# Attention block with a linear feed-forward on eight cores: the output sums and the feed-forward taken from one product with [Wo, Wo M], and a new table of the order of work

## The chip, the cores and the metric

One Trainium2 chip, eight cores (two dies of four). Four batches of 1024 tokens; two cores share a batch, and each works on 512 of its tokens as queries and on all 1024 as keys. There is no traffic between cores. The metric is the device time of the slowest core, in microseconds, as the median of several executions. An execution is some 2 us longer than the span from its slowest core's first to its last instruction.

## What is computed

For x of shape (4, 1024, 128), with 16 heads of 8 dimensions:

```
x = x + attention(layernorm(x)) @ Wo + bo      # causal softmax, rotary on q and k, q k v from one weight
x = x + real(ifft(fft(layernorm(x)) @ W)) + bf # over the feature axis: a linear map of 128 features
```

The layernorms have no weights of their own (eps 1e-5). Since the Fourier transforms are linear, the feed-forward is one real 128x128 matrix M, which the kernel computes from W and tables of cosines and sines: `feed_forward(y) = y M + bf`.

## The kernel before, in words

**The parts.** The heads go in four groups of four. For each group the scores are computed twice. First come the maxima: 9 "max" units a group (36 in all) fill a pair of PSUM banks with scores of queries by keys (`max_scores`, L715 and the mask L724), and VectorE reduces them (`take_max`, L1145). The maxima are cut into three bf16 parts on GpSimd (`cut_max`, L561 to L564), turned on TensorE (`turn_rows`, L734), copied by ScalarE (L1026) and sent by SyncE's queue (L491) into three rows of `q`. Then the scores come a second time, keys by queries, with the maximum already subtracted by these rows (`turned_scores`, L749 and L761; 40 "scores" items of two banks), ScalarE takes their exponentials (`weights_out`, L1003), and 40 "values" steps multiply them with the values and a column of ones (`values`, L779, float32). A group's outputs are copied (L992), turned (`turn_outputs`, L788) and divided by the sums (`normalize`, L1159 and L1160).

**The order.** It is written by hand in `TABLE`: a string with one letter for each item (M max, R rows, S scores, V values, T turned outputs, v, k, f for projection, selection and feed-forward weights, w for a matmul that only keeps TensorE busy). TensorE, ScalarE and VectorE each walk through this list and do their share of each item, so the table sets the order on all three. GpSimd goes through the eight sets of maxima in order (`for g, n in SETS`, L568 on), each when VectorE has it.

**The feed-forward's weights** are made under way: four matmuls with the tables (`ffn_transform`, L675), a copy, two matmuls (`ffn_matrix`, L681 and L682), a copy to `mffn` (L985). The row of the value bias (L688) goes to the bias `bo` on VectorE (L1170), and GpSimd adds `bo` to the core's own rows of x (L572), which stands behind the second set of maxima there. The first "values" step shares a bank with these and waits for `bias_ready`.

**The end.** The last group goes in two halves of 256 queries. For each: ScalarE copies the outputs (L1034), TensorE turns them (`turn_last`, L801), VectorE divides, TensorE turns `attn` (L878), ScalarE copies it to `aT` (L1039), and TensorE sums in one bank x (a product of `xo` with the identity, `residual`, L808) and `aT` with Wo (L884). VectorE takes mean and variance (L1187, L1190), ScalarE the root (L1044), VectorE the reciprocal (L1196). The normalized rows `yn` are formed (L1049 on ScalarE for one half, L1206 on VectorE for the other), turned (L902), copied (L1055) and multiplied with M into the same bank (L906). VectorE adds `bf` (L1211), and two DMAs store the halves (L521). Between these TensorE does six matmuls on zeros (`LAST_WARM`). The root needs another ScalarE table than the exponential; it is loaded behind the first half's copy (L914).

Of the kernel before, what the change touches and what calls it, by code (L numbers as in the profile page):

```python
# [11 lines left out]
P = 128  # L12
# [13 lines left out]
PARTS = 3  # L26
# [107 lines left out]

def half_tiles(half):
    return range(LAST_HALVES[half].start // P, LAST_HALVES[half].stop // P)
# [28 lines left out]
def value_banks(g, n):  # L165
# [11 lines left out]
KINDS = {"M": "max", "R": "rows", "S": "scores", "V": "values", "T": "turned outputs", "v": "project", "k": "select", "f": "feed"}  # L177
COUNTS = {"M": [len(u) for u in UNITS], "R": [len(sets) for sets in SETS_OF], "S": [len(i) for i in SCORE_ITEMS],
          "V": [len(steps) for steps in STEPS_OF], "T": [1] * (HG - 1), "v": [2], "k": [PARTS], "f": [4]}


def _order():
    left = {letter: [(KINDS[letter], g, n) for g, count in enumerate(COUNTS[letter]) for n in range(count)] for letter in KINDS}
    out = []
    for letter in TABLE.replace(" ", ""):
# [5 lines left out]
        if what == "values" and g < HG - 1 and n == len(STEPS_OF[g]) - 1:  # L191
# [8 lines left out]
S_AT = {w: n for n, w in enumerate(x for kind, g, n in ORDER if kind in ("rows", "scores")  # L200
                                   for x in ([(kind, g, n)] if kind == "rows" else [(kind, g, b) for b in SCORE_ITEMS[g][n]]))}
# [11 lines left out]
def _banks():  # L213
# [3 lines left out]
    for at, (what, g, n) in enumerate(ORDER):  # L217
# [10 lines left out]
        elif what in ("rows", "scores"):  # L228
            uses = [(what, g, n)] if what == "rows" else [(what, g, b) for b in SCORE_ITEMS[g][n]]
# [10 lines left out]
    return bank, after, near, far, s_before  # L240


BANK_OF, FREE_AFTER, NEAR, FAR, S_BEFORE_LATE = _banks()
# [5 lines left out]
LAST_WARM = 1, 2, 3  # L249


def build(nc, x_keys, x_own, first_in, sel_in, late_in_, bias_in, rope_in_, identb_in, mask_k, mask_q, ones_in, k_scr, q_scr, out):
    with ExitStack() as ctx:
# [26 lines left out]
        mffn = sb("mffn", [P, D])  # L280
# [31 lines left out]
        yn = sb("yn", [P, QT, D])  # L312
        ynT = sb("ynT", [P, NQ])
# [3 lines left out]
        shift3 = sb("shift3", [P, 2])  # L317
# [13 lines left out]
        SUM_BANK = [NEAR, FAR]  # L331
        TURNED = Y_BANK = [S_BANK[0], S_BANK[1]]
        A_BANK = [NEAR + 1, FAR + 1]
# [57 lines left out]
        own_biased = sem("own_biased")  # L391
        ring_filled = sem("ring_filled")
# [15 lines left out]
        shift3_done = sem("shift3_done")  # L408
        yn0_done = sem("yn0_done")
        yn1_done = sem("yn1_done")  # L410
        y_turned = sem("y_turned")
        ynT_done = sem("ynT_done")
        ffn_done = sem("ffn_done")
# [111 lines left out]
        def _(pool):  # L525
# [17 lines left out]

            steps = [0]
# [21 lines left out]
            for g, n in SETS:  # L566
                cut_max(g, n)
                if (g, n) == (0, 1):  # L568
# [7 lines left out]
        def _(pe):  # L576
# [94 lines left out]
            def ffn_transform(i):  # L671
                pe.wait_ge(late_done, 48)
                weights, tables = ((wr, wi), (wi, wr))[i], ((dc, dsn), (dc, dns))[i]
# [10 lines left out]
            def values_bias():  # L684
# [3 lines left out]
                pe.matmul(ps[:, fb, 3 * D:4 * D], bvw[:], wo, start=True, stop=True, skip_group_check=True).then_inc(bias_row, 1)  # L688
# [47 lines left out]
            key_halves = [slice(0, QB), slice(QB, P)]  # L736

# [57 lines left out]
            def turn_last(half):  # L795

                pe.wait_ge(s_read, len(S_AT))
                pe.wait_ge(ring_read, len(RING_AT))
                pe.wait_ge(oraw_last, half + 1)
                for j, at in tiles(half):  # L800
                    mm = pe.transpose(ps[:, TURNED[half], at], oraw[:, (HG - 1) % 2, j * P:(j + 1) * P], ident)  # L801
                mm.then_inc(last_turned, 1)

            def residual(half):

                pe.wait_ge(own_biased, 1)
                for j, at in tiles(half):
                    pe.matmul(ps[:, SUM_BANK[half], at], ident, xo[:, j, :], start=(j % 2 == 0), stop=False, skip_group_check=True)  # L808
# [5 lines left out]
            for at, (what, g, n) in enumerate(ORDER):  # L814
# [50 lines left out]
                elif what == "values":  # L865
                    if (g, n) == (0, 0):

                        pe.wait_ge(bias_ready, 1)
                    values(g, n)
                    if (g, n) == (HG - 1, len(STEPS_OF[HG - 1]) - 2):  # L870
                        turn_last(0)
# [431 lines left out]
```

## Time and profile before

| | us |
|---|---|
| median of 3 runs | 96.02 (95.93 to 98.18) |
| the profiled execution | 96.84 |
| its slowest core, first to last instruction | 94.8 (core 7) |
| spans of its eight cores | 92.4 to 94.8 |
| PE busy | 82.9 (87%) |
| DVE busy | 64.8 (68%) |
| ACT busy | 62.2 (66%) |
| POOL busy | 18.4 (19%) |

The profile is of one execution; its times count from the slowest core's first instruction. PE is TensorE, PEld its weight loads, DVE VectorE, ACT ScalarE, POOL GpSimd, SPq SyncE's queue. A busy share is an average over stages: the first 30 us load and project, up to about 70 us VectorE reduces maxima while TensorE does both kinds of scores, then there are scores, exponentials and values alone, and from about 84 us on the end. In an answer by order of time the first number of a row is its start, the second its length; "x8" is the count of records. A float32 matmul shows as two records. The releaser in brackets is what ended the idle time before a row. Rows named below are of core 7 unless a group says otherwise.

### The profile page before, as it was taken

Reading aid. Unit: us, or ns where it says so; the run is one execution under the profiler, and the core shown is the slowest. Engines: PE = TensorE matmul, PEld = TensorE weight load, DVE = VectorE, ACT = ScalarE, POOL = GpSimd, SP = SyncE. Lnnn points to the kernel's source line nnn. Section 1 sums busy time; section 2 is a strip of 40 time slices with the busy share of each in tenths; the row PEclk is TensorE's granted clock in tenths of the full one; section 3 lists DMA queues with packets and bytes.
Section 4 is the critical chain, followed back from the end, with each engine's and each line's share of the span. In section 5 each row is a group of like instructions: output and inputs, shape, how many; then the busy total and the mean of one; then the engine's idle time right before and its main releaser. Section 6 shows DMA issues by size and latency. Waiting matters only on the chain.

```text
span 94.8 us, 3378 instructions; the slowest of 8 cores (92.4 to 94.8 us)
## 1 busy us (share of the span) xinstructions
PE 82.9 (87%) x1439; PEld 45.2 (48%) x1439; DVE 64.8 (68%) x120; ACT 62.2 (66%) x125; POOL 18.4 (19%) x49
## 2 busy tenths in 40 slices
PE   4995999999988992799989899999999999999660
PEld 1312423563356640354555455445556566767240
DVE  3986298999999799377898989998750100214730
ACT  5036846875532740576877986899689999992610
POOL 7960018036300713000300033000320000000000
PEclk9999999999999999958999999999999999999999
DMA  0979996654452332331000000000000000000012
GB/s 21 227 242 280 209 233 189 191 154 118 109 168 76 110 103 70 121 119 67 3 8 8 0 7 1 1 0 7 3 10 0 10 0 7 7 0 0 0 43 68
DMA packets 7259, 7.08 MB, mean 75 GB/s; under 512 B 1410, under 2 KB 5698, under 8 KB 7246
## 3 DMA queue, kind: packets, MB, share of 16 engines
q1 hardware_dynamic: 7246, 6.88, 25.7%
q8 instruction: 11, 0.18, 0.8%
q14 instruction: 2, 0.02, 0.2%
HBM read 4.80 MB, written 2.03 MB: 72 GB/s over the span
## 4 chain that ended last, share of the span: by engine, by line
PE 52%; DMA 17%; ACT 11%; DVE 7%; SPq 6%; issue 3%; DVEq 0%
PE ps L779 18%; PE ps L749 13%; DMA q<-rows_out 8%; ACT pr L1003 6%; PE ps L715 5%; DMA xk<-in_x_keys 5%; DMA q_scr<-qparts 5%; PE ps L761 2%; PE ps L605 2%; PE ps L788 2%; SPq L480 2%; SPq L474 2%; PE ps L906 2%; SPq L484 2%; ACT xn L926 1%
## 5 line engine op out<-in xcount | busy, mean ns | idle before, releaser
L1145 DVE TENSOR_REDUCE negm<-ps 128x2 f32<-128x1024 f32 (+3 forms) x48 | 43.1, 952 | 4.8 <-PE ps L715 2.1
L1003 ACT ACTIVATE pr<-ps 128x512 f32<-128x512 f32 (+2 forms) x66 | 38.2, 637 | 10.6 <-PE ps L749 5.5
L779 PE MATMUL ps<-pr,vpad 128*32 128x256 f32 (+3 forms) x384 | 22.0, 337 | 0.2 <-issue 0.2
L749 PE MATMUL ps<-q,kb 51*64 51x256 bf16 (+7 forms) x384 | 15.7, 255 | 4.1 <-DMA q<-rows_out 2.4
L715 PE MATMUL ps<-kb,q 64*64 64x512 bf16 (+3 forms) x200 | 15.9, 341 | 0.5 <-DVE negm L1145 0.4
L749 PEld LDWEIGHTS ps<-q,kb 51*64 51x64 bf16 (+1 forms) x384 | 8.8, 107 | 10.7 <-issue 3.6
L779 PEld LDWEIGHTS ps<-pr,vpad 128*32 128x32 f32 x384 | 9.4, 110 | 6.1 <-issue 1.8
L1159 DVE RECIPROCAL rden<-ps 128x16 f32<-128x16 f32 (+1 forms) x5 | 1.2, 238 | 14.2 <-PE ps L788 12.0
L581 PE MATMUL ps<-warm 128*128 128x512 bf16 x26 | 9.4, 481 | 1.3 <-DVE warm L1082 1.2
L715 PEld LDWEIGHTS ps<-kb,q 64*64 64x64 bf16 x200 | 5.8, 108 | 8.7 <-issue 6.0
L561 POOL CAST mcut<-negm 128x8 bf16<-128x8 f32 x8 | 1.5, 189 | 39.2 <-DVE negm L1153 31.4
L724 PE MATMUL ps<-mk,mq 64*64 64x128 bf16 x128 | 6.6, 225 | 0.0
L761 PE MATMUL ps<-mq,mk 64*64 64x128 bf16 (+1 forms) x160 | 6.5, 207 | 0.0
L581 PEld LDWEIGHTS ps<-warm 128*128 128x128 bf16 x26 | 2.7, 114 | 5.7 <-issue 2.5
L539 POOL TENSOR_TENSOR krest<-kprod,kparts 128x256 f32<-128x256 f32 x4 | 2.6, 669 | 11.5 <-ACT kparts L941 11.5
L601 PE MATMUL ps<-xnT,first 128*128 128x512 f32 x8 | 4.1, 618 | 0.0
L724 PEld LDWEIGHTS ps<-mk,mq 64*64 64x64 bf16 x128 | 4.0, 112 | 0.0
L761 PEld LDWEIGHTS ps<-mq,mk 64*64 64x64 bf16 x160 | 3.8, 107 | 0.1
L626 PE MATMUL ps<-kparts,sel 128*64 128x512 bf16 x24 | 3.6, 389 | 0.0
L951 ACT ACTIVATE kb<-ps,first 115x512 bf16<-115x512 f32 x4 | 2.5, 682 | 0.8 <-PE ps L626 0.8
L1084 DVE MEMSET kb<- 128x3072 f32 x1 | 2.6, 2618 | 0.6 <-issue 0.6
L919 ACT ACTIVATE rstd<-mv,eps 128x4 f32<-128x4 f32 x2 | 0.6, 290 | 3.5 <-DVE mv L1074 3.5
(94 smaller groups left out, 93.0 us busy)
## 6 DMA issues: line engine op xcount, KB each, us to landing
kb<-k_scr SPq DMA_DIRECT2D x12, 96.0 KB
rope<-in_rope SPq DMA_DIRECT2D x2, 512.0 KB, 6.9
k_scr<-kparts SPq DMA_DIRECT2D x2, 288.0 KB, 3.7
q<-q_scr SPq DMA_DIRECT2D x6, 96.0 KB
xk<-in_x_keys SPq DMA_DIRECT2D x2, 256.0 KB, 3.8
late<-in_late SPq DMA_DIRECT2D x1, 384.0 KB, 5.1
k_scr<-kparts SPq DMA_DIRECT2D x2, 192.0 KB, 2.9
q_scr<-qparts SPq DMA_DIRECT2D x1, 288.0 KB, 3.1
```

Source lines behind the costliest of these rows:

```text
L539: pool.tensor_tensor(krest[:, half, c], kprod[:, half, 0, c], kparts[:, half, 0, c], ALU.subtract).then_inc(k_rested, 1)
L581: pe.matmul(ps[:, bank, :], warm[:, 0:P], warm[:], start=True, stop=True)
L601: pe.matmul(ps[:, K_BANK[half][j], :], wq[:, 2 + j, :], xnT[:, half * HALF:(half + 1) * HALF], start=True, stop=True).then_inc(k_projected, 1)
L626: mm = pe.matmul(ps[r * HALF_ROWS:(r + 1) * HALF_ROWS, SEL_K_BANK[j], :], sel[:, 1, a, 2 * r + j, SEL_COLUMNS[r]], kparts[:, half, a, :], ...
L715: mm = pe.matmul(ps[j * QB:(j + 1) * QB, bank + r, at:at + n], q[HALF_AT[r], 2 * g + j, x * QB:(x + 1) * QB], kb[HALF_AT[r], c // HALF, 2 ...
L724: mm = pe.matmul(ps[j * QB:(j + 1) * QB, bank + r, at:at + P], mq[mask_rows(r), 0:QB], mk[mask_rows(r), :], start=False, stop=True, skip_g ...
L749: mm = pe.matmul(ps[keys, bank, col:col + q1 - q0], kb[at, kt // HT, 2 * g + j, k0:k0 + QB], q[at, 2 * g + j, q0:q1], start=(col == 0), st ...
L761: mm = pe.matmul(blocks[:, two[0]:two[-1] + 1:max(two[-1] - two[0], 1), :], mk[at, keys], mq[at, 0:len(two) * QB], start=False, stop=True, ...
L779: mm = pe.matmul(ps[VC * e:VC * (e + 1), bank, q0:q1], vpad[:, kt, g * HPG + e, :], pr[:, EXP_AT[g, n] % P_RING, at:at + q1 - q0], start=( ...
L1003: act.activation(pr[:, at:at + len(banks), columns], ps[:, bank:bank + len(banks), columns], ACT.Exp, scale=SCALE).then_inc(s_read, len(ba ...
L1084: dve.memset(kb[:, :, 2:, :].bitcast(F32), 0.0).then_inc(kb_zeroed, 1)
L1145: ins = dve.tensor_reduce(negm[:, g, int(k0 > 0), :, x:x + 1], ps[:, bank:bank + 2, col:col + keys], AX_X, ALU.max, negate=True)
```

## The change

The feed-forward of a layernorm is linear in the sums s: `(s - mean) / std @ M = (s @ M') / std`, where M' is M with the mean taken out. That is had by setting to zero the first row of the cosine table (`centred`), so that nothing of frequency 0 is in M'. Then s and s M' come from one accumulation of 256 columns: the own rows turned (`xoT`) times `wide_in` = [I, M'], and `aT` times `wide_out` = [Wo, Wo M']. The result is `s + bf + (s M') * rstd`. The turning of `yn`, its copies and the product with M are gone from the end, and with them five of six matmuls on zeros. New before it: three copies and a memset on GpSimd, Wo turned (one transpose, one ScalarE copy), the product Wo M' (one matmul, one ScalarE copy), and the item O, which turns the four tiles of own rows once (one ScalarE copy of 512 columns). The item L (the first half's turn of the last outputs) now stands in the table; the first half's `attn` turn and both its own-row products stand ahead of the last values step. The load of the root's table stands behind the first half's `aT` copy. The addition of `bo` on GpSimd stands behind the first set of maxima (`OWN_BIASED_AFTER`). The table of the order is new.

```diff
+OWN_BIASED_AFTER = (0, 0)
 TABLE = (
-    "M Mvk Mkk Mw MwR Mv M Mff MfSf MS MRw MSVw MV MSw MSV MS MSVR MSV MSV MSVR MS MSV MSVV MS MSV MSVVS "
-    "MVR MSV MS MVS MSV MSV MSVV MRS MVSVTRS MVSSSSVVVRSS SVVTVVSSSVVV VSSSVVSTVVVV")
+    "M Mv Mkkk Mw MwR Mv M Mff MfS MfS MR MSV MV MOwwR MSV MS MSVS MS MVS MVS MRVS MVS MVS MVS MVS M "
+    "MSVVS MRV MSV MSV MSVR MSV MS MSVVST MSVR MSSVVSSSVVVR SSSVVTVVSSSV VVSSVSVVVTLS VVV")
...
+            pool.wait_ge(late_done, 48)
+            pool.tensor_copy(centred[:], dc).then_inc(constants_done, 1)
+            pool.tensor_copy(wide_in[:, 0, :], ident).then_inc(constants_done, 1)
+            pool.tensor_copy(wide_out[:, 0, :], wo).then_inc(constants_done, 1)
+            pool.wait_ge(constants_done, 3)
+            pool.memset(centred[0:1, :], 0.0).then_inc(constants_done, 1)
...
             for g, n in SETS:
                 cut_max(g, n)
-                if (g, n) == (0, 1):
+                if (g, n) == OWN_BIASED_AFTER:
                     pool.wait_ge(xo_in, 16)
                     pool.wait_ge(bias_ready, 1)
...
+                if i == 1:
+                    mm = pe.transpose(ps[:, fb, 3 * D:4 * D], wo, ident)
                 mm.then_inc(ffn_a, 1)
...
-                pe.matmul(ps[:, fb, 3 * D:4 * D], bvw[:], wo, start=True, stop=True, skip_group_check=True).then_inc(bias_row, 1)
+                pe.matmul(ps[:, fb, 0:D], woT[:], mffn, start=True, stop=True, skip_group_check=True)
+                pe.matmul(ps[:, fb, D:2 * D], bvw[:], wo, start=True, stop=True, skip_group_check=True).then_inc(bias_row, 1)
...
+            def turn_own():
+                bank = free_bank(("own", 0, 0))
+                pe.wait_ge(own_biased, 1)
+                for j in range(QT):
+                    mm = pe.transpose(ps[:, bank, j * P:(j + 1) * P], xo[:, j, :], ident)
+                mm.then_inc(s_filled, 1)
...
                 for j, at in tiles(half):
-                    pe.matmul(ps[:, SUM_BANK[half], at], ident, xo[:, j, :], start=(j % 2 == 0), stop=False, skip_group_check=True)
+                    pe.matmul(ps[:, SUM_BANK[half], j % 2 * 2 * D:(j % 2 + 1) * 2 * D], xoT[:, j * P:(j + 1) * P],
+                              wide_in[:].rearrange("p w d -> p (w d)"), start=(j % 2 == 0), stop=False, skip_group_check=True)
...
+                    if (g, n) == (HG - 1, len(STEPS_OF[HG - 1]) - 1):
+                        turn_attention(0)
+                        residual(0)
                     values(g, n)
...
-                    mm = pe.matmul(ps[:, SUM_BANK[half], at], aT[:, j * P:(j + 1) * P], wo,
-                                   start=False, stop=True, skip_group_check=True)
+                    mm = pe.matmul(ps[:, SUM_BANK[half], j % 2 * 2 * D:(j % 2 + 1) * 2 * D], aT[:, j * P:(j + 1) * P],
+                                   wide_out[:].rearrange("p w d -> p (w d)"), start=False, stop=True, skip_group_check=True)
...
-            turn_attention(0)
-            residual(0)
             turn_last(1)
             residual(1)
-            keep_warm(LAST_WARM[0], PV_BANK)
             project_attention(0)
             turn_attention(1)
-            keep_warm(LAST_WARM[1], PV_BANK)
+            keep_warm(LAST_WARM, LAST_PV[1])
             project_attention(1)
...
-                    dve.wait_ge(bias_row, 1)
-                    dve.tensor_tensor(bo, bo, ps[:, FFN_BANK, 3 * D:4 * D], ALU.add).then_inc(bias_ready, 1)
+                    dve.wait_ge(w_product_out, 1)
+                    dve.tensor_tensor(bo, bo, ps[:, FFN_BANK, D:2 * D], ALU.add).then_inc(bias_ready, 1)
...
+            turned_out(0)
+            bring_table(ACT.Sqrt)
+            last_out(1)
+            turned_out(1)
...
+                dve.tensor_tensor(sums_biased[:, last_tiles(half), :], sums(half)[:, :, 0, :],
+                                  bf.rearrange("p (o d) -> p o d", o=1).to_broadcast([P, 2, D]), ALU.add)
...
+                for t in half_tiles(half):
+                    ins = dve.scalar_tensor_tensor(out=xo[:, t, :], in0=sums(half)[:, t % 2, 1, :], scalar=rs3[:, t:t + 1],
+                                                   in1=sums_biased[:, t, :], op0=ALU.mult, op1=ALU.add)
+                ins.then_inc(result_done, 1)
```

Three places of the order matter below. On GpSimd, where the first two sets of maxima are cut (the rows of group 0: `ring_read` and `joined` are VectorE's signals that a set of maxima is complete), before:

```order
L564 TENSOR_TENSOR mcut<-mrest,mcut 128x2x4 [waits pool_step]
L561 CAST mcut<-negm 128x2x4 [waits joined]
L562 TENSOR_TENSOR mrest<-negm,mcut 128x2x4 [waits pool_step]
L563 CAST mcut<-mrest 128x2x4 [waits pool_step]
L564 TENSOR_TENSOR mcut<-mrest,mcut 128x2x4 [waits pool_step]
L572 TENSOR_TENSOR xo<-xo,biases 128x512 [waits bias_ready,xo_in]
```

and changed:

```order
L585 TENSOR_TENSOR mcut<-mrest,mcut 128x2x4 [waits pool_step]
L593 TENSOR_TENSOR xo<-xo,biases 128x512 [waits bias_ready,xo_in]
L582 CAST mcut<-negm 128x2x4 [waits joined]
L583 TENSOR_TENSOR mrest<-negm,mcut 128x2x4 [waits pool_step]
L584 CAST mcut<-mrest 128x2x4 [waits pool_step]
L585 TENSOR_TENSOR mcut<-mrest,mcut 128x2x4 [waits pool_step]
```

The addition of the bias, and with it the wait for `bias_ready`, moved ahead of the second cut. On VectorE the instruction that gives `bias_ready` stood right behind the ninth max unit's join; in the changed kernel it stands behind the tenth unit's reduction and waits for a ScalarE copy:

```order
L1185 TENSOR_TENSOR negm<-negm 128x2x4 [waits ring_read]
L1177 TENSOR_REDUCE negm<-ps 128x2 [waits ring_filled]
L1209 TENSOR_TENSOR biases<-biases,ps 128x128 [waits w_product_out]
L1177 TENSOR_REDUCE negm<-ps 128x2 [waits ring_filled]
```

On TensorE, the end from the last scores item on, changed (before, the rows behind the last scores item were the last T, L788, four values steps with `turn_last` ahead of the fourth, and then the end as told above):

```order
L793 MATMUL ps<-mq,mk 64x2x64 x4
L811 MATMUL ps<-pr,vpad 32x256 [waits s_read]
L811 MATMUL ps<-pr,vpad 32x256 x3
L811 MATMUL ps<-pr,vpad 32x192 [waits s_read]
L811 MATMUL ps<-pr,vpad 32x192 x3
L811 MATMUL ps<-pr,vpad 32x64 x4
L849 MATMUL ps<-first,attn 128x128 [waits attn_done]
L849 MATMUL ps<-first,attn 128x128
L843 MATMUL ps<-wide_in,xoT 128x256 [waits s_read]
L843 MATMUL ps<-wide_in,xoT 128x256
L811 MATMUL ps<-pr,vpad 32x128 [waits s_read]
L811 MATMUL ps<-pr,vpad 32x128 x3
```

The last values step now has a turn of `attn` and two products of 256 columns ahead of it.

## Rows read from the trace of the kernel before

**Rows 1.** Cores: span and mean granted TensorE clock of two cores

```profile
core 6: 93.4 us, clock 0.998
core 7: 94.8 us, clock 0.980
```

**Rows 2.** Busy time by stretch: PE, PEld, DVE, ACT, POOL, then granted clock

```profile
62.00:67.00 5.00, 4.92 (x128) 2.68 (x124) 4.74 (x8) 4.28 (x9) 0.39 (x2) 1.00 0.02 4
72.00:77.00 5.00, 4.94 (x128) 3.23 (x121) 0.55 (x2) 4.74 (x8) 0.00 (x0) 1.00 0.02 5
```

**Rows 3.** Chain that ended last, in order of time: start, length, piece

```profile
60.38 0.37 ACT pr L1003
...
82.28 1.23 PE ps L779 x32
83.50 0.38 PE ps L801 x2
...
84.87 0.45 PE ps L808 x4
```

**Rows 4.** Timeline of the middle: start, length, engine, instructions

```profile
31.03 0.17 DVE L1153 TENSOR_TENSOR negm<-negm 128x8 f32<-128x8 f32 x1
31.26 0.19 POOL L561 CAST mcut<-negm 128x8 bf16<-128x8 f32 x1 [6.25 <-DVE negm L1153]
31.58 0.29 DVE L1170 TENSOR_TENSOR biases<-biases,ps 128x128 f32<-128x128 f32 x1 [0.38 <-PE ps L688]
32.07 0.20 POOL L564 TENSOR_TENSOR mcut<-mrest,mcut 128x8 bf16<-128x8 f32 x1
32.23 1.27 POOL L572 TENSOR_TENSOR xo<-xo,biases 128x512 f32<-128x512 f32 x1
32.67 0.23 PE L734 MATMUL ps<-identb,mcut 128*24 128x128 bf16 x1
38.36 0.41 PE L749 MATMUL ps<-q,kb 64*64 64x256 bf16 x8 [2.19 <-DMA q<-rows_out]
```

**Rows 5.** Busy time by stretch at the fall and rise of the clock

```profile
39.50:40.00 0.50, 0.45 (x12) 0.28 (x16) 0.50 (x1) 0.40 (x2) 0.00 (x0) 0.90 0.38 143
43.00:43.50 0.50, 0.50 (x12) 0.29 (x9) 0.50 (x2) 0.40 (x1) 0.00 (x0) 0.69 0.34 111
```

**Rows 6.** Core 6, timeline and chain: the same scores item, the same turn

```profile
37.52 0.41 PE L749 MATMUL ps<-q,kb 64*64 64x256 bf16 x8 [1.03 <-DMA q<-rows_out]
81.92 0.38 PE ps L801 x2
```

**Rows 7.** Groups of instructions of DVE: busy, mean ns of one, idle before

```profile
L1145 DVE TENSOR_REDUCE negm<-ps 128x2 f32<-128x1024 f32 x24 | 28.6, 1221 | 4.4 <-PE ps L715 2.0 <-PE ps L724 1.7
L1206 DVE TENSOR_SCALAR yn<-ps,mv,rs 128x128 f32<-128x128 f32 x2 | 0.7, 404 | 0.0
```

**Rows 8.** Timeline of the end

```profile
83.15 1.28 ACT L914 ACT_TABLE_LOAD   x1
83.80 0.43 PE L779 MATMUL ps<-pr,vpad 128*32 128x128 f32 x8
84.55 0.36 ACT L1034 COPY oraw<-ps 128x256 f32<-128x256 f32 x1
86.89 0.37 ACT L1039 COPY aT<-ps 128x256 f32<-128x256 f32 x1 [1.62 <-PE ps L878]
87.21 0.25 DVE L1190 BATCH_NORM_AGGREGATE mv<-st 128x2 f32<-128x6 f32 x2
87.32 0.71 PE L884 MATMUL ps<-late,aT 128*128 128x128 f32 x4
88.10 0.49 DVE L1187 BATCH_NORM_STATS2 st<-ps 128x6 f32<-128x128 f32 x2
89.24 0.17 DVE L1196 RECIPROCAL rs<-rs 128x2 f32<-128x2 f32 x1 [0.37 <-ACT rs L1044]
92.11 0.42 DVE L1211 TENSOR_TENSOR xo<-ps,biases 128x256 f32<-128x256 f32 x1 [0.97 <-PE ps L906]
```

More of the change, by code:

```diff
@@ L174 @@
 TABLE = (
-    "M Mvk Mkk Mw MwR Mv M Mff MfSf MS MRw MSVw MV MSw MSV MS MSVR MSV MSV MSVR MS MSV MSVV MS MSV MSVVS "
-    "MVR MSV MS MVS MSV MSV MSVV MRS MVSVTRS MVSSSSVVVRSS SVVTVVSSSVVV VSSSVVSTVVVV")
-KINDS = {"M": "max", "R": "rows", "S": "scores", "V": "values", "T": "turned outputs", "v": "project", "k": "select", "f": "feed"}
+    "M Mv Mkkk Mw MwR Mv M Mff MfS MfS MR MSV MV MOwwR MSV MS MSVS MS MVS MVS MRVS MVS MVS MVS MVS M "
+    "MSVVS MRV MSV MSV MSVR MSV MS MSVVST MSVR MSSVVSSSVVVR SSSVVTVVSSSV VVSSVSVVVTLS VVV")
+KINDS = {"M": "max", "R": "rows", "S": "scores", "V": "values", "T": "turned outputs", "v": "project", "k": "select", "f": "feed",
+         "O": "own", "L": "last"}
 COUNTS = {"M": [len(u) for u in UNITS], "R": [len(sets) for sets in SETS_OF], "S": [len(i) for i in SCORE_ITEMS],
-          "V": [len(steps) for steps in STEPS_OF], "T": [1] * (HG - 1), "v": [2], "k": [PARTS], "f": [4]}
+          "V": [len(steps) for steps in STEPS_OF], "T": [1] * (HG - 1), "v": [2], "k": [PARTS], "f": [4], "O": [1], "L": [1]}
 def _order():
@@ L199 @@
 RING_AT = {w: n for n, w in enumerate(w for w in ORDER if w[0] in ("max", "turned outputs"))}
-S_AT = {w: n for n, w in enumerate(x for kind, g, n in ORDER if kind in ("rows", "scores")
-                                   for x in ([(kind, g, n)] if kind == "rows" else [(kind, g, b) for b in SCORE_ITEMS[g][n]]))}
+S_AT = {w: n for n, w in enumerate(x for kind, g, n in ORDER if kind in ("rows", "own", "scores")
+                                   for x in ([(kind, g, n)] if kind != "scores" else [(kind, g, b) for b in SCORE_ITEMS[g][n]]))}
 S_BANK = [0, 1, 2]
@@ L227, in _banks @@
             ring += 1
-        elif what in ("rows", "scores"):
-            uses = [(what, g, n)] if what == "rows" else [(what, g, b) for b in SCORE_ITEMS[g][n]]
+        elif what == "last":
+            bank[what, g, n], after[what, g, n] = slots.pop(0)
+        elif what in ("rows", "own", "scores"):
+            uses = [(what, g, n)] if what != "scores" else [(what, g, b) for b in SCORE_ITEMS[g][n]]
             if at < LATE_FROM:
@@ L239, in _banks @@
                 slots.append((first, ("s", s)))
-    return bank, after, near, far, s_before
-BANK_OF, FREE_AFTER, NEAR, FAR, S_BEFORE_LATE = _banks()
+    for n, (first, free) in enumerate(slots):
+        bank["tail", 0, n], after["tail", 0, n] = first, free
+    return bank, after, s_before
+BANK_OF, FREE_AFTER, S_BEFORE_LATE = _banks()
 FIRST = 6 * D + 6
@@ L1046, in _ @@
             last_root(0)
-            act.wait_ge(shift3_done, 1)
-            for t in half_tiles(0):
-                ins = act.activation(yn[:, t, :], ps[:, SUM_BANK[0], t % 2 * P:(t % 2 + 1) * P], ACT.Identity, bias=shift3[:, t % 2:t % 2 + 1],
-                                     scale=rs3[:, t:t + 1])
-            ins.then_inc(yn0_done, 1)
             last_root(1)
-            for half in range(2):
-                act.wait_ge(y_turned, half + 1)
-                act.copy(ynT[:, LAST_HALVES[half]], ps[:, Y_BANK[half], 0:2 * P]).then_inc(ynT_done, 1)
         @block.vector
@@ L1174, in _ @@
                     normalize(g, BANK_OF[what, g, n], range(QT)).then_inc(ring_read, 1)
-            def sums(half):
-                return ps[:, SUM_BANK[half], 0:2 * P].rearrange("p (j d) -> p j d", d=D)
-            for half in range(2):
-                dve.wait_ge(last_turned, half + 1)
-                normalize(HG - 1, TURNED[half], half_tiles(half)).then_inc(attn_done, 1)
+                elif what == "last":
+                    last_normalize(0)
             def last_stats(half):
```

121 lines of the change are left out of this document (59 added, 62 removed).

## The prediction

> **What bounds the kernel now.** I read the cores first, then the busy time by stretch, then the chain of waits, then the order of time at the places that the change touches. The cores [rows 1] show that the slowest is slow for two reasons: it waits longer, and its TensorE clock was lower for a while; 1.4 us lie between core 7 and core 6. The stretches [rows 2] show TensorE busy for 4.92 and 4.94 of 5 us in two stages in which VectorE is busy for 4.74 and then 0.55, and ScalarE for 4.28 and 4.74. The busy share of TensorE is not its load, since matmuls overlap; what decides is the chain [rows 3]: its last ScalarE piece is an exponential at 60.38, and from then to the last turn of outputs at 83.50 it never leaves TensorE. So in the last 23 us before the end a matmul more is time more. ScalarE is near its own limit there. Behind 83.50 the chain goes through all engines, one short step after another, to VectorE's last addition, which ends at 92.53 [rows 8]. The profiled execution took 96.84, 2.04 more than its span of 94.8, of which 2.27 lie behind that addition (the store).
>
> **The middle.** Before, VectorE joins the second set of maxima at 31.03, GpSimd cuts it from 31.26 to 32.27, TensorE turns it at 32.67 without a wait, and the scores item that needs these rows starts at 38.36, after 2.19 us in which TensorE stood idle for the transfer [rows 4]. The addition of the bias to the own rows takes GpSimd 1.27 us, behind the cut, and nobody waits for it.
> Changed, it stands ahead of the cut and needs `bias_ready`. The tenth max unit is filled right behind the first scores item, at about 31.5; its reduction is 1.22 us [rows 7], to 32.8 (the copy of Wo M', a ScalarE step behind two exponentials of 0.6 each, is about as late). Then 0.29 for the addition of the bias row, to 33.1, 1.27 on GpSimd, to 34.4, and 1.0 for the cut: 35.4. TensorE comes to its turn of the rows at 32.67 plus 0.2 for the product Wo M', so it stands still for 2.5 us, with everything in the table behind it. The order shows what is queued: max unit, scores, values, max, values, max; the same items took from 32.67 to 36.17 before, 3.5 us with two matmuls on zeros. Now O is there (four float32 records of the kind that took 0.45 in [rows 3], so 0.45), the third rows item (0.16) and one max unit more (0.34): 4.45, so the scores item could start at 39.9. Its rows came 5.7 us after their turn before (38.36 less 32.67) on core 7, and some 0.9 less on core 6, whose item started at 37.52 with the middle otherwise alike [rows 6]; from 35.4 that is 40.2 to 41.1. The transfers that were ahead of them in the queue are then 2.7 us older, so I take 40.2. Against 38.36 this is 1.85 later, of which the max unit and the rows item (0.5) are only moved ahead, and a matmul on zeros behind it is gone (0.3): **+1.0**.
> The wait also costs clock. Behind the 2.19 us without a matmul, core 7's granted clock fell at 39.5 from 2.4 to 1.2 GHz, and was back at about 43.2 [rows 5]. Core 6 waited for 1.03 and kept its clock; from this scores item to the turn of the last outputs it took 44.40 us [rows 6], core 7 45.14 [rows 3, 4]. That is 0.74 for the lower clock. The new wait is as long as the one of core 7, so the profiled execution pays that before and after: **0** against it. But on cores such as core 6 it is new, since this wait hangs on GpSimd and not on a transfer; the spread of the cores should shrink and all should be near the slowest.
>
> **The front.** The three copies of 128 columns on GpSimd are at most 0.3 each (1.27 for 512 columns, [rows 4]), and the memset less; they run in the pause before the first cut, whose rows then wait for SyncE's queue in any case. The turn of Wo and the product with it are 0.2 each on TensorE and two copies on ScalarE, which idles there. If nothing hid them, it would be 0.4. I take **0**; what TensorE does there is in front of its new wait.
>
> **Ahead of the last values step.** The first half's turn of `attn` (half of 0.45) and its two products of 256 columns (two of 128 took 0.45 with their passes [rows 3], so 0.9) came after the last values step and now come ahead of it. TensorE is the chain here, so its last values step, which ended at 84.23 [rows 8], comes later by 1.0 + 0.2 + 0.9, at about **86.35**. From below the 1.1 could cost nothing, if TensorE had gaps; the chain says that it has none.
>
> **The end, from there.** ScalarE copies the first half's `aT` at about 85.4 (0.37, after a turn that ends at 85.0), and behind it stands the load of the root's table: from the load's start to the next copy 1.40 (83.15 to 84.55, [rows 8]). So the copy of the second half's outputs starts at 86.8 and not at 86.35. The step that was 0.3 late before is 0.45 late now. 0.37 for this copy: 87.15. TensorE then does in its own order: turn 0.2, own rows 0.9, the first half's product 0.9, turn of `attn` 0.4: 89.6 (VectorE's division, 0.5, is hidden under them). Copy 0.4: 90.0. The second half's product, 0.9 plus 0.2 to its reader: 91.1. VectorE has meanwhile the first half, from 89.35: 0.49 + 0.25 statistics, 0.42 for the sum with `bf` (the root lies beside it), 0.17 reciprocal, two scaled additions. These have no row; the nearest are 0.40 for 128 columns out of PSUM with two pointers [rows 7] and a quarter less for a plain addition. I take 0.40, which is nearest in kind: 2.25 with gaps, to 91.6. The second half follows without a pause: 2.25, **93.85**. Before, VectorE was done 4.5 us after the second half's product (88.03 to 92.53, [rows 8]); now 2.75. So the feed-forward's removal does save 1.75 there, but the product itself ends 3.1 later.
> **Sum:** 93.85 less 92.53 is +1.3: 98.1 against the execution of 96.84, and 97.3 on the median of 96.02. I forecast **97.3**.
> On the table load the Trainium skill ("ScalarE: Activation LUTs", section "What ACT_TABLE_LOAD costs") states 1.28 us and 1.38 us more for a drain, 2.66 in all. The trace agrees with the load, 1.28, and shows no drain where the load of before stands [rows 8]. By the rule the sum would be +2.7.
>
> **The rivals.**
> *TensorE has room after all (22%).* For it: VectorE's 36 max units bound the middle too (4.74 of 5, [rows 2]), and in the new order they are fed while the scores item waits, so the wait at the rows may only replace the old one. If so, the last values step stays at 84.23 and the shorter end alone counts: 7.5 us behind it where there were 8.3, -0.8, 95.2. Against it: the chain.
> *The old wait goes and no new one comes (6%).* If the bias row were ready before the second cut, the 2.19 us would be gone besides: 93.0. Against it: the two waits in the order.
> *The wait costs every core its clock and starves VectorE (26%).* This is the other side. Place: behind the turn of the second rows. If rows come at 41.1 and not at 40.2, +0.9; and if the median executions of before, whose slowest core is by 0.8 better than in the profile (96.84 less 96.02), owed that to a clock that did not fall, they now pay 0.74: 97.3 + 1.6 = 98.9. It decides once TensorE's new wait is over about 2 us on all cores.
> *A second cost of the table load (2%)*. A drain of the length of the load itself in front of the next copy, which the trace of before does not show, would move the copy at 86.8 by 1.3: 98.6. The skill's section named above has such a drain.
> The forecast's own case has 44%, with 96.6 to 98.1 for its unknowns (rows 0.5 either way, scaled additions at 0.3: -0.4).
>
> **How the numbers follow.** About 2% is what a measurement of this kernel tells from no change: 94.1 and 97.94. Faster is the second rival, 6%. Slower is the third and the fourth, 28%, and a tenth of the forecast's case, 4%: 32%. Within 2% is the rest, 62%. The range: 95.0 takes in most of the first rival, 98.9 most of the third; the second and the fringes are left out.
>
> **What would show it.** In the changed profile: the rows' turn (L759) idle for 2 us or more on GpSimd's mcut at about 33 to 35.4, the own-rows addition (L593) ahead of it, a lower clock behind it on all eight cores, and the spans of the cores closer together; the last values step behind 86; the last copy of outputs starting right behind the table load; statistics of the second half right behind the first half's additions; the end 2.75 us behind the last product. The forecast is wrong if the last values step is at 84.5 or earlier (then TensorE was not the bound), if L759 waits for less than 1 us, or if the span of the slowest core stays under 94.8.

## The result and the profile after

The changed kernel is slower: 100.18 us median (99.06 to 100.77) against 95.97 (95.66 to 98.18) for the kernel before on the same chip. The ratio is 1.040, with a 95% interval of 1.035 to 1.044. The forecast was 97.3, with a range up to 98.9; no execution came under 99.06. (A fifth execution, of 99.67, is not in this median; it is among the five counted by clock below.) The profiled execution took 99.06, with a span of 96.7 us on core 2. (The profiled execution of the kernel before took 96.84, with 94.8 on core 7.) The forecast was short by 2.9 us.

All ratios compare only executions within 1.5% of the fastest of their kernel, and since the kernel before has many beyond that, medians of all its executions are given beside them.

The cores first, as in [rows 1], here all eight:

```profile
core 0: 94.8 us, clock 1.000
core 1: 94.3 us, clock 0.987
core 2: 96.7 us, clock 0.982
core 3: 94.8 us, clock 0.986
core 4: 96.3 us, clock 0.982
core 5: 96.5 us, clock 0.968
core 6: 96.2 us, clock 0.975
core 7: 96.0 us, clock 0.978
```

They fall in two groups: three cores at 94.3 to 94.8 and five at 96.0 to 96.7, and the longer ones are those with the lower mean clock. About 1.7 us lie between the means of the groups.

The middle, timeline of core 2, changed kernel, answering to [rows 4] (start, length, engine, instruction, idle time before it and its releaser):

```profile
31.30 0.17 DVE L1185 TENSOR_TENSOR negm<-negm 128x8 f32<-128x8 f32 x1
31.84 1.23 DVE L1177 TENSOR_REDUCE negm<-ps 128x2 f32<-128x1024 f32 x1 [0.37 <-PE ps L749]
...
32.98 0.28 DVE L1209 TENSOR_TENSOR biases<-biases,ps 128x128 f32<-128x128 f32 x1
...
33.40 1.26 POOL L593 TENSOR_TENSOR xo<-xo,biases 128x512 f32<-128x512 f32 x1 [8.24 <-DVE biases L1209]
...
35.41 0.20 POOL L585 TENSOR_TENSOR mcut<-mrest,mcut 128x8 bf16<-128x8 f32 x1
...
35.66 0.28 PE L759 MATMUL ps<-identb,mcut 128*24 128x128 bf16 x1 [2.46 <-POOL mcut L585]
...
40.64 0.23 PE L759 MATMUL ps<-identb,mcut 128*24 128x128 bf16 x1
...
41.04 0.41 PE L781 MATMUL ps<-q,kb 64*64 64x256 bf16 x8
```

VectorE has the second set of maxima ready at 31.47 (31.30 and 0.17; 31.20 on core 7 before), but the bias row is ready only at 33.26. GpSimd waits for it, adds it to the own rows for 1.26 us, and only then cuts. TensorE stands still for 2.46 us. This wait is there on every core, with the same length (2.46 or 2.47). The scores item starts at 41.04 and waits for no transfer. Core 3 has the same wait, but look at how long it takes from this turn of rows to the third one (timeline of PE, core 3, changed kernel):

```profile
35.54 0.23 PE L759 MATMUL ps<-identb,mcut 128*24 128x128 bf16 x1 [2.46 <-POOL mcut L585]
39.11 0.23 PE L759 MATMUL ps<-identb,mcut 128*24 128x128 bf16 x1
```

3.57 us, where core 2 took 4.98 for the same items. The busy time by stretch says why (columns as in [rows 2], changed kernel, core 2):

```profile
34.00:36.00 2.00, 0.34 (x5) 0.22 (x9) 0.55 (x2) 0.02 (x1) 1.39 (x5) 0.90 0.31 104
36.00:38.00 2.00, 2.00 (x36) 0.95 (x34) 1.29 (x2) 0.89 (x3) 0.00 (x0) 0.50 0.04 11
38.00:40.00 2.00, 2.00 (x27) 1.02 (x28) 1.42 (x2) 0.00 (x0) 0.78 (x4) 0.74 0.13 31
```

and the same of core 0:

```profile
36.00:38.00 2.00, 2.00 (x45) 0.90 (x34) 1.98 (x3) 0.66 (x2) 0.47 (x3) 1.00 0.03 8
```

TensorE is busy for 2.00 of 2 us on both; the granted clock is 0.50 (1.2 GHz) on core 2 and 1.00 (2.4 GHz) on core 0, and core 2 gets 36 records done where core 0 gets 45. The clock was lower on five of the eight cores (2, 4, 5, 6 and 7), behind the same 2.46 us without a matmul. On core 2 it was lower for about 3.4 us: 0.4, 2.0 and 1.0 us of the three stretches, if a mean of 0.90 is 0.4 us of 2 at half clock.

The end, timeline of core 2, changed kernel (compare [rows 8]):

```profile
86.11 0.37 ACT L1032 COPY aT<-ps 128x256 f32<-128x256 f32 x1 [0.69 <-PE ps L849]
86.50 1.28 ACT L941 ACT_TABLE_LOAD   x1
86.87 0.42 PE L811 MATMUL ps<-pr,vpad 128*32 128x128 f32 x8
87.80 0.20 ACT L941 ACTIVATE table_probe<-vpad 128x1 f32<-128x1 f32 x1
87.91 0.35 ACT L1028 COPY oraw<-ps 128x256 f32<-128x256 f32 x1
88.41 0.41 PE L833 MATMUL ps<-first,oraw 128*128 128x128 f32 x2 [1.11 <-ACT oraw L1028]
...
91.22 1.13 PE L926 MATMUL ps<-wide_out,aT 128*128 128x256 f32 x4 [0.46 <-ACT aT L1032]
91.28 0.39 DVE L1225 TENSOR_TENSOR sums_biased<-ps,biases 128x256 f32<-128x256 f32 x1
...
91.92 0.61 DVE L1233 SCALAR_TENSOR_TENSOR xo<-ps,rs,sums_biased 128x128 f32<-128x128 f32 x2
92.45 0.48 DVE L1220 BATCH_NORM_STATS2 st<-ps 128x6 f32<-128x128 f32 x2
...
93.78 0.61 DVE L1233 SCALAR_TENSOR_TENSOR xo<-ps,rs,sums_biased 128x128 f32<-128x128 f32 x2
```

The last values step ends at 87.29 (84.23 in [rows 8]), VectorE at 94.39 (92.53). Behind the table load stands the last copy of outputs, and TensorE waits 1.11 us for it. On the cores that kept their clock (0, 1 and 3) the last values step ends at 84.9 to 85.4.

### The profile page after: what moved, and what is told of

Read it like the earlier page. It is cut to its first block and busy times, and to the rows that moved or that the text cites. A ratio compares the mean times of both kernels' runs of the same rounds, so it can differ in the third digit from the quotient of the medians.

```text
span 96.7 us, 3357 instructions; the slowest of 8 cores (94.3 to 96.7 us)
## 1 busy us (share of the span) xinstructions
PE 81.0 (84%) x1425; PEld 44.0 (45%) x1428; DVE 64.6 (67%) x121; ACT 61.4 (63%) x123; POOL 19.2 (20%) x53
## 5 line engine op out<-in xcount | busy, mean ns | idle before, releaser
L811 PE MATMUL ps<-pr,vpad 128*32 128x256 f32 (+3 forms) x384 | 22.6, 341 | 0.1
L602 PE MATMUL ps<-warm 128*128 128x512 bf16 x19 | 6.8, 495 | 1.4 <-DVE warm L1114 1.2
L602 PEld LDWEIGHTS ps<-warm 128*128 128x128 bf16 x21 | 2.2, 119 | 5.3 <-issue 2.4
L1066 ACT COPY rows_out<-ps 24x128 bf16<-24x128 bf16 x8 | 2.0, 250 | 3.2 <-PE ps L759 3.2
L759 PE MATMUL ps<-identb,mcut 128*24 128x128 bf16 x8 | 1.8, 229 | 2.5 <-POOL mcut L585 2.5
L1139 DVE SCALAR_TENSOR_TENSOR ps<-ps,first,rope 128x512 f32<-128x512 f32 x2 | 1.5, 756 | 2.5 <-DMA rope<-in_rope 2.5
```

The source lines that it names most:

```text
L602: pe.matmul(ps[:, bank, :], warm[:, 0:P], warm[:], start=True, stop=True)
L811: mm = pe.matmul(ps[VC * e:VC * (e + 1), bank, q0:q1], vpad[:, kt, g * HPG + e, :], pr[:, EXP_AT[g, n] % P_RING, at:at + q1 - q0], start=( ...
L1066: act.copy(rows_out[rows, g, n, :], ps[rows, BANK_OF[what, g, n], 0:P // 2].bitcast(BF16)).then_inc(s_read, 1)
```

## The experiments

Two theories were to be told apart, each about the loss of 4%. **A:** the loss is the placement of the own-row additions (with OWN_BIASED_AFTER = (0, 0) they stand ahead of the second cut); its price has two parts, the time of the wait itself and the lower clock that follows it, and the second is the one that the forecast left out. **B:** the loss is the heavier end (products of 256 columns, a later table load) or the new table. The runs came in three groups, each with runs of the kernel before beside it: the first four on one chip, the next three and then the last four on another.

**1. Additions behind the second cut.** The smallest edit that takes the wait away:

```diff
-OWN_BIASED_AFTER = (0, 0)
+OWN_BIASED_AFTER = (0, 1)
```

> The changed kernel with one edit: the addition of the bias to the own rows stands behind the second cut on GpSimd again. Theory A, the wait of 2.46 us at the second rows turn and the lower clock behind it are most of the loss: the wait falls to under 0.3 us, the scores item that needs the rows starts 2 us or more earlier than 40.1 to 41.0, cores lose their clock only where the transfer comes late, and the time falls from 99.7 by 2 to 3 us, to 96.7 to 97.7. Theory B, the wider product and the work ahead of the last values step are the loss, and the wait only replaced the old wait for the transfer: the time stays above 99. Whatever is left over 96.0 is the price of the new table and the new end together.

Measured: 95.72 us (95.55 to 96.34, 10 executions), 1.001 of the kernel before (0.998 to 1.004), whose median was 95.83 there. One line of placement is worth 4% and is the whole loss; theory B falls as an explanation of the result (whether the end could be lighter is asked below). The order of time of core 4 of this run shows it:

```profile
32.68 0.23 PE L759 MATMUL ps<-identb,mcut 128*24 128x128 bf16 x1
32.95 1.27 POOL L593 TENSOR_TENSOR xo<-xo,biases 128x512 f32<-128x512 f32 x1 [0.71 <-DVE biases L1209]
...
36.81 0.23 PE L759 MATMUL ps<-identb,mcut 128*24 128x128 bf16 x1
```

The turn of rows is done without a wait before the addition even starts, and no core has a mean clock under 0.984 in any of the ten executions. The time is a microsecond under what theory A had expected (96.7 to 97.7): the placement cost more than the 2 to 3 us that were set for it. On no core of this profile does TensorE wait for the transfer of the second rows either, for which it stood idle for 0.62 to 2.19 us on the eight cores before. So this is a kernel with neither wait, and it is not faster than the kernel before.

**2. The wait kept, the clock kept.** Ten matmuls on zeros are put ahead of the turn of rows, so that TensorE is held up as long but does not stand idle:

```diff
-    "M Mv Mkkk Mw MwR Mv M Mff MfS MfS MR MSV MV MOwwR MSV MS MSVS MS MVS MVS MRVS MVS MVS MVS MVS M "
+    "M Mv Mkkk Mw MwR Mv M Mff MfS MfS MwwwwwwwwwwR MSV MV MOwwR MSV MS MSVS MS MVS MVS MRVS MVS MVS MVS MVS M "
```

> The changed kernel with ten matmuls on zeros of 512 columns (0.21 us each, 2.1 in all) ahead of the second rows turn on TensorE, where it stood idle for 2.46 us; nothing else is moved, so the wait stays and only the clock is kept. If the lower clock costs what the cores of the changed profile say (the cores with it end 1.4 us behind those without it), no core has a granted clock under 2.4 GHz between 35 and 41, all cores end as cores 0, 1 and 3 did, and the time falls by 1.4 to 2 us, to about 98. If the clock is a companion and not a cause, the time stays at 99.7.

Measured: 97.46 (97.02 to 97.82), 1.018 (1.011 to 1.024). The order of time of PE on core 4 (with nine records of the ten), and the busy time by stretch of core 2:

```profile
33.70 2.10 PE L868 MATMUL ps<-warm 128*128 128x512 bf16 x9 [0.34 <-ACT pr L1043]
35.84 0.23 PE L759 MATMUL ps<-identb,mcut 128*24 128x128 bf16 x1
```

```profile
36.00:38.00 2.00, 2.00 (x56) 1.07 (x48) 1.69 (x3) 0.82 (x3) 0.25 (x2) 1.00 0.06 21
```

The turn of rows is as late as in the changed kernel (35.84; 35.66 there), the clock is 1.00 on all eight cores, and 56 records are done in the stretch in which the changed kernel did 36. So the wait itself costs 1.7 us (97.46 less 95.72). The changed kernel was timed in another series, so the ratios are compared: 1.040 less 1.018 is 0.022, 2.1 us of 96, for the lower clock. Both parts are clear of zero. Which of them is the larger is not settled: the interval of this run alone, of four executions, is 1.3% wide.

**3. The placement alone, in the kernel before.**

```diff
-                if (g, n) == (0, 1):
+                if (g, n) == (0, 0):
```

> The kernel before with one edit: the addition of the bias to the own rows ahead of the second cut. bias_ready came at 31.87, so the cut would end at about 34.2 and TensorE would wait 1.5 us at the rows turn. Theory A: the rows come 1.5 us later, the scores item too, and all cores have two idle times close together, so the clock falls on more of them: slower by 1.5 to 2.5 us, 97.5 to 98.5. If the wait is only moved from the transfer to the cut: within 0.5 us of 96.0.

Measured: 97.32 (96.75 to 103.38), 1.015 (1.009 to 1.021). Core 0 of this run:

```profile
31.84 1.27 POOL L572 TENSOR_TENSOR xo<-xo,biases 128x512 f32<-128x512 f32 x1 [7.05 <-DVE biases L1170]
...
33.86 0.20 POOL L564 TENSOR_TENSOR mcut<-mrest,mcut 128x8 bf16<-128x8 f32 x1
...
34.11 0.23 PE L734 MATMUL ps<-identb,mcut 128*24 128x128 bf16 x1 [1.55 <-POOL mcut L564]
```

The wait is 1.55 us here, since the bias row is ready sooner (31.69 against 33.26): it does not wait for the copy of Wo M' and a tenth reduction. The same mechanism costs 1.5% with nothing else changed; 1.5 to 2.5 us had been expected, and it was 1.5 (97.32 less 95.83).

**4. The table load ahead of the copy of aT,** in the changed kernel, so that the last copy of outputs does not stand behind the load:

```diff
+            bring_table(ACT.Sqrt)
             turned_out(0)
-            bring_table(ACT.Sqrt)
             last_out(1)
```

> The changed kernel with the load of the root's table ahead of the first half's copy to aT, not behind it. The load then starts with the last exponential's end at 85.43 and not at 86.50, its next copies follow at 86.8 and 87.3, and the second half's outputs are copied when the last values step ends (87.3) and not at 87.91. If the load is on the path as the sum had it, faster by 0.6 us; if TensorE's own order (two products of 0.9 ahead of the turn of attn) hides it, no difference. Rival: the first half's statistics come later and push VectorE's second half: then 0.3.

Measured: 98.95 (97.65 to 99.86), 1.023 (1.015 to 1.032). Core 2 of this run:

```profile
85.17 1.28 ACT L941 ACT_TABLE_LOAD   x1
...
86.57 0.35 ACT L1032 COPY aT<-ps 128x256 f32<-128x256 f32 x1
...
87.09 0.37 ACT L1028 COPY oraw<-ps 128x256 f32<-128x256 f32 x1 [0.17 <-PE ps L811]
87.61 0.41 PE L833 MATMUL ps<-first,oraw 128*128 128x128 f32 x2 [0.58 <-ACT oraw L1028]
```

The last copy of outputs is now released by the last product and not by the table load, and from the first half's turn of outputs to the second half's 3.89 us pass on every core instead of 4.41: 0.52 less. The middle was as in the changed kernel, and its clock dominated the spread again: core 0 was at 1.2 GHz until 42 and had 97.2, core 7 kept its clock and had 94.1. The expected 0.6 is thus seen in the trace as 0.52. The time does not price it: 1.023 against 1.040 is 1.6 us, more than the edit explains, with four executions and a clock that comes and goes. Runs 9 and 10 below do.

**5. Both edits, 6. the old order of the middle, 7. the end in another order.** Run 6 has the edit of run 1 and the table of the kernel before, with the items O and L put in:

```diff
-    "M Mv Mkkk Mw MwR Mv M Mff MfS MfS MR MSV MV MOwwR MSV MS MSVS MS MVS MVS MRVS MVS MVS MVS MVS M "
-    "MSVVS MRV MSV MSV MSVR MSV MS MSVVST MSVR MSSVVSSSVVVR SSSVVTVVSSSV VVSSVSVVVTLS VVV")
+    "M Mvk Mkk Mw MwR Mv M Mff MfSf MS MRw MSVw MV MOSw MSV MS MSVR MSV MSV MSVR MS MSV MSVV MS MSV MSVVS "
+    "MVR MSV MS MVS MSV MSV MSVV MRS MVSVTRS MVSSSSVVVRSS SVVTVVSSSVVV VSSSVVSTVVVLV")
```

Run 7 has both edits of runs 1 and 4, and TensorE's end in this order:

```diff
             turn_last(1)
-            residual(1)
             project_attention(0)
             turn_attention(1)
+            residual(1)
             keep_warm(LAST_WARM, LAST_PV[1])
             project_attention(1)
```

> The change with half 1's own-row additions behind half 0's cut again (the first run's edit) and the last table load ahead of the copy of half 0's turned scaled outputs (the fourth run's edit). If the two savings are independent (the wait and its clock in the middle, 0.52 us between the two turns of scaled outputs at the end), the time is the first run's 95.72 less 0.5, 95.2 us, with the slowest spans at about 92.9. If the end is bound elsewhere when the middle is fast, it stays at 95.7.

> Half 1's own-row additions behind half 0's cut, and the middle's order of steps as in the kernel before: its table stays, with the own turn put in at the same place and the last values' fillers at the end. It tells the new table from the new arithmetic and the new end. If the new table is worth nothing, it runs as the first run did, 95.7 us; if the new table is what brings the last values' steps forward, it is 0.5 to 1.0 us slower, 96.2 to 96.7.

> As the run with both edits, with half 0's product and its residual ahead of half 1's turn of scaled outputs and its product, so that VectorE has the first half's additions, statistics and scaled additions out of the way while the second half's product runs. If the end is bound by VectorE taking the two halves one behind the other (3.5 us of it behind the last product), 0.5 to 0.8 us come off: 94.4 to 94.7 us. If the last product is only put off by what goes ahead of it on TensorE (1.0 us), the time is that of the run with both edits or up to 0.5 us above it.

Measured, beside 97.47 for the kernel before: both edits 96.10, 0.987 (0.981 to 0.992), where 95.2 was expected; old order 98.59, 1.009 (1.003 to 1.015), where 96.2 to 96.7 was expected; reordered end 96.35, 0.990 (0.984 to 0.996), where one expectation had 94.4 to 94.7 and the other up to 0.5 us above run 5. The old order (run 6) is 2.2% slower than run 5. Some 0.5 us of that is the table load, which run 6 has behind the copy and run 5 ahead of it (runs 9 and 10 below); the rest, about 2 us, goes with the order. Where a part of it goes shows in the order of time of PE on core 4 of run 6:

```profile
82.23 0.44 PE L833 MATMUL ps<-first,oraw 128*128 128x128 f32 x2
83.23 0.44 PE L849 MATMUL ps<-first,attn 128*128 128x128 f32 x2 [0.56 <-DVE attn L1192]
...
86.00 0.41 PE L833 MATMUL ps<-first,oraw 128*128 128x128 f32 x2 [1.11 <-ACT oraw L1028]
```

Between the first half's turn and the turn of its `attn` the new table has a scores item and 24 matmuls of values (1.4 us) that cover VectorE's division; the old order has nothing left there, and 0.56 us of waiting appear. Another 0.6 of waiting for a reduction stand in its middle, where the new order has none. And on its three slowest cores (2, 3 and 6) TensorE again waits for the transfer of the second rows, for 0.57, 0.79 and 1.12 us, a wait that the new order does not have. The rest stays open. So the new table was not for nothing: with the old one the new end loses. Run 7 showed no gain over run 5, and six executions of each, 0.25 us apart in the median, do not decide between them.

**8. Matmuls on zeros at the old wait,** in the kernel before, ahead of the scores item of [rows 4] that waits for the transfer:

```diff
-    "M Mvk Mkk Mw MwR Mv M Mff MfSf MS MRw MSVw MV MSw MSV MS ..."
+    "M Mvk Mkk Mw MwR Mv M Mff MfSf MS MRw MSVw MV MwwwwwwSw MSV MS ..."
```

> The kernel before with six matmuls on zeros (some 1.3 us at full clock) ahead of the scores item that waits for the first rows' transfer; nothing else. If a core whose TensorE stands idle there for 2 us loses its clock and 0.7 us or more by it, and the slowest of the eight sets the time, the kernel before gets faster by 0.5 to 1.5 us, and no core is at the lower clock between 36 and 46. If the lower clock costs nothing because of slack behind it, it stays or gets up to 0.3 us slower, on the cores whose rows come early.

**9 to 11. Runs 1, 5 and 7 again,** all on one chip with run 8.

> The first run's kernel again, beside the others of this call on one chip: 1.001 of the kernel before there. It is the base for the two runs below.

> Half 1's own-row additions behind the second cut and the last table load ahead of the copy of aT, again, to be compared on one chip with the run above: 0.5 us less if the 0.52 us between the two turns of scaled outputs come through to the end, 0 if something else binds there.

> The reordered end again on the same chip. In the traces so far the end behind the second turn of last outputs was 0.55 us shorter on every core and that turn up to 0.1 to 0.3 later. If that is real, 0.3 us less than the run above; if the later turn eats it, no difference.

Measured, 12 executions each, 35 of the kernel before:

| kernel | median of all | ratio | interval |
|---|---|---|---|
| before | 96.34 | | |
| 8 before, zeros at the wait | 96.27 | 1.006 | 1.002 to 1.011 |
| 9 additions behind the cut | 96.26 | 1.004 | 1.000 to 1.008 |
| 10 and table load first | 95.73 | 0.999 | 0.995 to 1.003 |
| 11 and end reordered | 95.18 | 0.994 | 0.990 to 0.999 |

Each edit brings its half microsecond in the medians (96.26, 95.73, 95.18), 0.5 us expected for the first and 0.3 for the second; the intervals of neighbouring ratios overlap, and the second gain is the one that runs 5 and 7 did not show. The last kernel is ahead of the kernel before by 1.2 us in the medians of all executions and by 0.6% in the ratio, whose interval ends at 0.999. The end of run 11, core 2:

```profile
83.73 1.03 PE L926 MATMUL ps<-wide_out,aT 128*128 128x256 f32 x4
...
85.89 1.03 PE L926 MATMUL ps<-wide_out,aT 128*128 128x256 f32 x4
...
86.13 0.61 DVE L1233 SCALAR_TENSOR_TENSOR xo<-ps,rs,sums_biased 128x128 f32<-128x128 f32 x2
86.96 0.50 DVE L1220 BATCH_NORM_STATS2 st<-ps 128x6 f32<-128x128 f32 x2 [0.21 <-PE ps L926]
...
88.30 0.61 DVE L1233 SCALAR_TENSOR_TENSOR xo<-ps,rs,sums_biased 128x128 f32<-128x128 f32 x2
```

VectorE now finishes the first half at 86.74 and waits 0.21 for the second half's product; in the changed kernel it went from one half into the other (92.53 and 92.45) and was the bound. From the second half's turn (83.48) to the end (88.91) it is 5.4 us, on every core of runs 7 and 11, where the changed kernel takes 6.0 (88.41 to 94.39).

**All executions by clock.** Span and mean clock are known for all eight cores of each execution. A core that spends 3.4 us at half clock loses 1.8% of a span of 95, so it shows 0.982. Mean spans, with the count of cores:

| kernel | over 0.983 | 0.965 to 0.983 | under 0.965 |
|---|---|---|---|
| changed (5 executions) | 94.8 (6) | 96.3 (29) | 97.8 (5) |
| run 2, busy wait (4) | 94.4 (32) | none | none |
| run 1 (10) | 92.8 (80) | none | none |
| run 3 (5, without the one of 103.38) | 93.3 (16) | 94.4 (23) | 95.7 (1) |
| before, last group (35) | 92.7 (244) | 94.3 (28) | 95.4 (8) |
| run 8 (12) | 93.2 (95) | 96.3 (1) | none |
| run 11 (12) | 92.0 (96) | none | none |

In the changed kernel a core pays 1.5 us if it loses its clock for about 3.4 us, and 3.0 if for longer; 34 of 40 do, and the slowest core of each of the five executions is one of them, in three of the five with a mean clock under 0.965. In the kernel before 36 of 280 do. They fall into 19 of its 35 executions, whose median is 97.05, where that of the other 16 is 95.76. Run 8 shows the other side: six matmuls on zeros remove nearly all of these, and cost every core 0.5 us. The gain of 0.5 to 1.5 us that one of its two expectations had did not come: the median stays, and the ratio is 0.6% worse. In these runs zeros in idle time paid where most cores lost their clock (run 2) and not where few did.

## Why the prediction was wrong

**The wait: right.** The turn was forecast at 35.4 and came at 35.66 (35.01 to 35.54 on the others), the wait 2.5 and 2.46. The scores item was forecast at 40.2; it came at 39.52 on core 3 and, at the lower clock, at 41.04 on core 2.

**The last values step: on the path, but 0.9 short.** The sum was +2.1. The four cores of the kernel before that kept their clock (2, 3, 5 and 6) end this step at 81.6 to 82.9, the changed kernel's cores 0, 1 and 3 at 84.9 to 85.4: +3.0 in the means. Of the 0.9 that are missing the later scores item is 0.3 (39.3 to 39.5 against 36.8 to 37.5, +2.2 where +1.85 was forecast); the rest stays open. TensorE had no room, and the first rival falls; so does the second, as the wait is there. The second rival's price falls too: run 1 has neither wait and took 95.72, not 93.0.

**"0 for the clock": this is the step that failed.** With the clock kept and the wait still there, run 2 is at 1.018, which is 97.7 on the 95.97 of the result and 0.4 above the forecast; the changed kernel is at 1.040. So the term that was put at nothing measures 0.022, about 2.1 us, and it is most of the miss of 2.9. It was wrong in three ways.

First, the size: 0.74, taken from cores 7 and 6 of the profile [rows 3, 4, 6]. From the scores item to the next turn of rows the same two cores are 0.87 apart (5.23 and 4.36 us). Behind the new wait the same 3.4 us at the lower clock cost 1.4 (4.98 against 3.57 between two turns) and 1.5 in the mean spans, twice the price. A reason that fits is the room that TensorE has at full clock. Core 6 before, at the place that the price came from, against core 3 changed, behind the new wait:

```profile
40.00:42.00 2.00, 1.56 (x41) 0.88 (x39) 2.00 (x3) 1.80 (x4) 0.00 (x0) 1.00 0.32 102
```

```profile
38.00:40.00 2.00, 2.00 (x29) 1.10 (x27) 2.00 (x3) 0.88 (x3) 0.44 (x3) 1.00 0.12 29
```

TensorE is busy for 1.56 of 2 us there, with VectorE and ScalarE near their limit, and for 2.00 here. No run moves one wait to the other place, so this reason is argued and not shown.

Second, the reasoning that the execution "pays that before and after". That holds for core 7 of that one execution. Executions of the kernel before split by it (95.76 and 97.05 in the last group), and its median of 96.02, 0.8 under the profiled 96.84, is most likely of the kind that did not pay; the clocks of those three executions are not known. I carried the 0.8 over to the changed kernel as if that had executions without a lost clock. It has none among five. And three of the five have a slowest core with a mean clock of 0.958 or 0.959, which stayed lower for longer than the 3.4 us that were priced; the median is 1.1 above the profiled execution, the best of the five.

Third, what makes a core lose its clock was read from two cores, one with 2.19 us of waiting and one with 1.03. Core 0 of the same profile waited for 1.30 and fell as well (and core 1 for 1.29):

```profile
37.63 0.41 PE L749 MATMUL ps<-q,kb 64*64 64x256 bf16 x8 [1.30 <-DMA q<-rows_out]
```

```profile
40.00:42.00 2.00, 1.86 (x40) 1.16 (x32) 1.51 (x2) 1.43 (x3) 0.00 (x0) 0.50 0.38 131
```

So four of the eight cores before (0, 1, 4 and 7) had lost their clock behind 1.29 to 2.19 us, and that profile already pointed to most cores losing it behind a wait of 2.5 on all. "Over about 2 us" in the third rival was too high a point: run 3 lost it on 24 of 40 cores with 1.55.

The third rival, with 26%, had this mechanism and its place. At 98.9 it was 1.3 short. Of its two terms the later rows (+0.9) did not come, as the scores item waited for no transfer. Without them, 97.3 and the measured 1.5 for a lost clock give 98.8; with the 3.0 of cores that lose it for longer it is 100.3, and the median was 100.18.

**The table load: as forecast, and no drain.** The copy that was to start at 0.45 behind the last values step started 0.62 behind it (87.91 against 87.29), straight after the load and its probe. The Trainium skill ("ScalarE: Activation LUTs", section "What ACT_TABLE_LOAD costs") has 1.28 us for the load and 1.38 more for a drain. Here the load took 1.28, and from its start to the start of the next copy it was 1.41; the fourth rival falls.

**The end: 0.4 too long.** From the last values step to VectorE's end 7.1 us were measured and 7.5 forecast. The two scaled additions were mis-sized: 0.61 together, not 0.8, in each half. The split was off as well: VectorE ends 2.04 behind the last product (L926, to 92.35) and not 2.75, since that product ended 5.1 us behind the last values step and not 4.75. VectorE going from half to half without a pause was right, and run 11 turned that into 0.5 us. A reading beside it was wrong: the 2.27 us of the store lie inside the span of 94.8, not in the 2.04 by which the execution is longer.

**"Spans closer together" and "a lower clock on all eight cores": wrong.** The wait is equal on all, the clock is not; five of eight lost it. The spans of the profile reach from 94.3 to 96.7, as far as before.

## What to carry to other kernels

A wait that a change puts on every core at the same place has to be priced twice: its length, and the clock that it may cost on each core; with eight cores the slowest paid it in every execution of the changed kernel, while shorter and unequal waits were paid in about half of those before. Read the clock of all cores at such a wait, and not of two, before saying which length is safe. Where one helper engine does several small jobs, put the one that nobody waits for behind the one that TensorE waits for: here additions of 1.27 us ahead of a cut, with the wait of 1.8 us for their own input, cost 4%. And where a profiled execution and a median differ, look at the clocks of their cores before carrying the difference over to a changed kernel.

## What was not expected of the hardware

The same idle time gave a lower clock on some cores and not on others: after 2.46 us without a matmul, five of eight cores in the profile and all eight in two other executions; after 1.55 us, 24 of 40 in five executions of run 3; and before the change, cores with 1.29 and 1.30 us lost it where cores with 1.03 to 1.16 did not. And the lower clock lasts for different times, about 3.4 us on core 2 of the changed kernel and until 42, some 7 us, on core 0 of run 4, though TensorE was busy for 1.99 to 2.00 of each 2 us there. The Trainium skill ("TensorE: Matmul & The Clock Gate", "Part 1: The HAM clock gate") describes the monitor of activity behind this as running free of the kernel, so that the place of a transition varies between runs of one kernel; the spread of these cores agrees with that.

How many cores of the kernel before lost their clock also differed between two series on one chip: 34 of 88 with a median of 97.47 beside runs 5 to 7, and 36 of 280 with 96.34 beside runs 8 to 11. Kernels of different series are therefore compared by their ratios to the kernel before, and not by their times.
